# The feed-forward part of a gated cross-attention block on eight cores: from three fp32r products of halves to one fp32 product

### What is the reference?

```python
def ffn(u):                                            # u: (128, 512), x2 less its mean and over its deviation
    rw = sum(top_k(u @ gate_w, 2))                     # (128, 1), 8 columns of logits
    h = relu(u @ up_w) ** 2                            # (128, 1024)
    shared = h @ down_w                                # (128, 512)
    lat = u @ fc1_w                                    # (128, 256)
    routed = ((lat @ expert_w) * rw) @ fc2_w           # (128, 256) @ (256, 512)
    return layernorm(shared + routed) * gamma + beta

x2 = x + tanh(g_xattn) * cross_attention(layernorm(x), ctx, Wq, Wk, Wv, Wo)
out = x2 + tanh(g_ffn) * ffn(layernorm(x2))
```

### What was edited?

All products of the feed-forward part take the factors as they were loaded, in fp32, with one matmul for each tile in place of three. The splits of the weights, of x2T, of the latent activations and of the middle layer are gone from all engines. The up product is turned round: the weight tile is now the stationary side and x2T the moving one, so the middle layer comes out transposed, in 32 matmuls of 128 columns in place of 24 of 512, and its eight transposes are gone. The square becomes a product of the PSUM bank with its rectified copy, on VectorE. The down product writes all 512 columns of one bank. The load of gamma and beta moves behind the down weights. The kernel's arithmetic before the feed-forward part is as it was.

```diff
-UP_CHUNKS, UP_PARTS, DOWN_PARTS = 2, 4, 4
+UP_CHUNKS, UP_PARTS, DOWN_PARTS = 4, 4, 4
...
-HIGH, LOW = 0, 1
-PRODUCTS = ((HIGH, HIGH), (HIGH, LOW), (LOW, HIGH))
...
-FIRST_LOW_POOL = [2]
-UP_LOW_POOL, UP_LOW_DVE = [(0, 1), (0, 0), (0, 2), (0, 3), (1, 0)], [(1, 1), (1, 2), (1, 3)]
-DOWN_LOW_POOL, DOWN_LOW_DVE = [0, 1, 2, 3, 4, 5], [6, 7]
...
-        relu = wq_sb[:, 0:2].rearrange("p j k c -> p (j k c)")
-        h = wq_sb[:, 2:4].rearrange("p j k c -> p (j k) c")
...
+        relu = wq_sb[:, 0:2].rearrange("p j k c -> p (j k c)").rearrange("p (m t) -> p m t", m=MT)
+        hT = wq_sb[:, 2:4].rearrange("p j k c -> p (j k c)").rearrange("p (m t) -> p m t", m=MT)
...
-        def hT_bank(u):
-            return t_bank[u // 2] if u % 2 else (s_bank[1], o_bank[0])[u // 2]
+        def h_bank(u):
+            return (t_bank[0], t_bank[1], s_bank[1], o_bank[0])[u]
...
-            for n in range(UP_PARTS):
-                c, part = divmod(n, UP_PARTS // UP_CHUNKS)
-                sp.dma_start(up_sb[:, c, part * per_up:(part + 1) * per_up], up[n]).then_inc(up_in[n], 16)
-            sp.dma_start(affine_sb[:, :], affine.to_broadcast([P, 2 * D])).then_inc(affine_in, 16)
+            for u in range(UP_PARTS):
+                sp.dma_start(up_sb[:, u], up[u]).then_inc(up_in[u], 16)
             for n in range(DOWN_PARTS):
                 tiles = slice(n * per_down, (n + 1) * per_down)
                 sp.dma_start(down_sb[:, tiles], down[:, tiles]).then_inc(down_in[n], 16)
+            sp.dma_start(affine_sb[:, :], affine.to_broadcast([P, 2 * D])).then_inc(affine_in, 16)
...
-            for c, k in UP_LOW_POOL:
-                pool.wait_ge(up_high[c][k], 1)
-                nc.gpsimd.tensor_tensor(up_split[:, 1, c, k], up_sb[:, c, k], up_split[:, 0, c, k].bitcast(FP32),
-                                        ALU.subtract).then_inc(up_low[c][k], 1)
-            for m in DOWN_LOW_POOL:
-                pool.wait_ge(down_high[m], 1)
-                nc.gpsimd.tensor_tensor(down_split[:, 1, m], down_sb[:, m], down_split[:, 0, m].bitcast(FP32),
-                                        ALU.subtract).then_inc(down_low[m], 1)
             pool.wait_ge(var3_ready, 1)
             nc.gpsimd.tensor_tensor(rstd3[:, :], vare3[:, :], mhalf[:, :], ALU.pow).then_inc(rstd3_ready, 1)
...
             def rectify(u):
-                c, n = divmod(u, 2)
-                act.wait_ge(up_full, c + 1)
-                nc.scalar.activation(relu[:, u * 2 * P:(u + 1) * 2 * P], t_bank[c][:, n * 2 * P:(n + 1) * 2 * P],
-                                     ACT.Relu).then_inc(relu_ready, 1)
...
             take_out(0)
             exponentials(2, 1)
             exponentials(3, 0)
             exponentials(3, 1)
-            first_high_half(1)
             take_sums(3)
             take_out(2)
-            up_high_half(1, 0)
-            up_high_half(1, 3)
-            up_high_half(0, 3)
-            up_high_half(1, 1)
-            up_high_half(1, 2)
+            act.wait_ge(mean_parts, 1)
+            nc.scalar.activation(means[:, :], a_bank[1][:, 0:P], ACT.Copy).then_inc(mean_evac, 1)
+            rectify(0)
+            act.wait_ge(first_full, 1)
+            nc.scalar.activation(lat[:, :], o_bank[1][:, 0:LAT], ACT.Copy).then_inc(lat_ready, 1)
+            rectify(1)
+            act.wait_ge(latT_full, 1)
+            nc.scalar.activation(latT[:, :, :], tokens_of(s_bank[0], LT), ACT.Copy).then_inc(latT_ready, 1)
             act.wait_ge(affine_in, 16)
             nc.scalar.activation(gbeta[:, :], beta, ACT.Copy, scale=tgates[:, 1:2]).then_inc(gbeta_ready, 1)
...
-            down_high_half(0)
-            down_high_half(1)
-            for k in range(LT):
...
-            square(1)
             rectify(2)
-            down_high_half(6)
             act.wait_ge(exp_full, 1)
             act.wait_ge(rw_ready, 1)
-            nc.scalar.activation(moe_split[:, 0, :], a_bank[1][:, 0:LAT], ACT.Copy, scale=rw[:, 0:1]).then_inc(moe_high, 1)
+            nc.scalar.activation(moe[:, :], a_bank[1][:, 0:LAT], ACT.Copy, scale=rw[:, 0:1]).then_inc(moe_ready, 1)
             rectify(3)
-            square(2)
+            act.wait_ge(moeT_full, 1)
+            nc.scalar.activation(moeT[:, :, :], tokens_of(o_bank[1], LT), ACT.Copy).then_inc(moeT_ready, 1)
             nc.scalar.activation(ggamma[:, :], gamma, ACT.Copy, scale=tgates[:, 1:2]).then_inc(ggamma_ready, 1)
...
+            def square_full(u):
+                dve.wait_ge(relu_ready, u + 1)
+                nc.vector.tensor_tensor(hT[:, squares[u], :], tokens_of(h_bank(u), 2), relu[:, squares[u], :],
+                                        ALU.mult).then_inc(h_full, 1)
...
-            up_high_half(0, 0)
             take_out(1)
             take_sums(2)
-            first_high_half(0)
-            first_high_half(3)
-            first_low_half(1)
             head_outputs(2)
             head_outputs(3)
-            up_high_half(0, 1)
             take_out(3)
-            first_low_half(0)
-            first_low_half(3)
...
             for n, ks in enumerate(pairs):
                 dve.wait_ge(attended, n + 1)
-                nc.vector.tensor_tensor(x2T_split[:, 0, ks, :], tokens_of(s_bank[n], 2), xT[:, ks, :], ALU.add).then_inc(x2T_high, 1)
-                if n == 0:
-                    up_high_half(0, 2)
-            for n, ks in enumerate(pairs):
                 nc.vector.tensor_tensor(x2T[:, ks, :], tokens_of(s_bank[n], 2), xT[:, ks, :], ALU.add).then_inc(x2T_ready, 1)
-            for n, ks in enumerate(pairs):
-                dve.wait_ge(x2T_high, n + 1)
-                dve.wait_ge(x2T_ready, n + 1)
...
-                                    ALU.subtract).then_inc(expert_low, 1)
+            square_full(0)
+            dve.wait_ge(lat_ready, 1)
+            chained(nc.vector.max(top8[:, :], o_bank[1][:, LAT:FIRST]))
+            nc.vector.tensor_tensor(rw[:, :], top8[:, 0:1], top8[:, 1:2], ALU.add).then_inc(rw_ready, 1)
+            square_full(1)
             dve.wait_ge(mean_full, 1)
             chained(nc.vector.reduce_sum(mean_off[:, :], a_bank[1][:, P:2 * P:MEAN], AX.X))
...
             nc.vector.tensor_tensor(x2_mean[:, :], mv[:, 0:1], mean_off[:, :], ALU.subtract).then_inc(mean_ready, 1)
-            def split_hidden(u):
-                dve.wait_ge(square_ready, u + 1)
-                chained(nc.vector.tensor_copy(h_split(0, squares[u]), h[:, squares[u], :]))
...
-                                           op1=ALU.subtract).then_inc(moe_low, 1)
+            square_full(2)
+            square_full(3)
             dve.wait_ge(gbeta_ready, 1)
             dve.wait_ge(mean_ready, 1)
+            dve.wait_ge(x2_full, 1)
             nc.vector.scalar_tensor_tensor(out=xg[:, :], in0=a_bank[0][:, :], scalar=x2_mean[:, 0:1], in1=gbeta[:, :],
                                            op0=ALU.add, op1=ALU.add)
-            split_hidden(2)
-            split_hidden(3)
-            for m in DOWN_LOW_DVE:
...
-            dve.wait_ge(x2_full, 1)
             chained(nc.vector.bn_stats(stats2[:, :], a_bank[0][:, :]))
             chained(nc.vector.bn_aggr(mv2[:, :], stats2[:, :]))
...
+            dve.wait_ge(y_full, 1)
+            chained(nc.vector.bn_stats(stats3[:, :], s_bank[0][:, :]))
+            chained(nc.vector.bn_aggr(mv3[:, :], stats3[:, :]))
...
-            def project_first(part, w, ks, last_of_sum=False):
+            def project_first(ks):
                 for k in ks:
-                    pe.wait_ge(x2T_low if part else x2T_high, k // 2 + 1)
-                    pe.wait_ge((first_low if w else first_high)[k], 1)
-                    last = nc.tensor.matmul(o_bank[1][:, 0:FIRST], x2T_split[:, part, k, :], first_split[:, w, k, :],
-                                            start=(part + w + k == 0), stop=(last_of_sum and k == KT - 1))
-                if last_of_sum:
+                    pe.wait_ge(x2T_ready, k // 2 + 1)
+                    last = nc.tensor.matmul(o_bank[1][:, 0:FIRST], x2T[:, k, :], first_w[:, k, :],
+                                            start=(k == 0), stop=(k == KT - 1))
+                if k == KT - 1:
                     last.then_inc(first_full, 1)
-            def expand(c, part, w, ks, last_of_sum=False):
-                for k in ks:
-                    pe.wait_ge(x2T_low if part else x2T_high, k // 2 + 1)
...
-                if last_of_sum:
+            def expand(u, ks=range(KT)):
+                pe.wait_ge(up_in[u], 16)
+                for i in range(2):
+                    for k in ks:
+                        pe.wait_ge(x2T_ready, k // 2 + 1)
+                        last = nc.tensor.matmul(h_bank(u)[:, i * P:(i + 1) * P], up_sb[:, u, k, i * P:(i + 1) * P],
+                                                x2T[:, k, :], start=(i + k == 0), stop=(i == 1 and k == KT - 1))
+                if k == KT - 1:
                     last.then_inc(up_full, 1)
-            def transpose_hidden(u):
```

(172 more changed lines are left out.)

69 lines of the change are left out of this document (2 added, 67 removed).

### What does the profiler show before the change?

One profiled execution on the slowest core, in us unless ns is written; L12 is line 12 of the kernel. 1 busy time (PEld: TensorE's weight loads), 2 busy tenths in 40 slices (PEclk: granted clock), 3 DMA queues, 4 the chain that ended last, 5 costly groups with the idle time before them and its releaser, 6 DMA issues.

```text
span 65.0 us, 1032 instructions; the slowest of 8 cores (59.0 to 65.0 us)
## 1 busy us (share of the span) xinstructions
PE 50.1 (77%) x337; PEld 42.1 (65%) x337; DVE 47.2 (73%) x101; ACT 29.2 (45%) x62; POOL 30.2 (46%) x36
## 2 busy tenths in 40 slices
PE   5999309999998998997958999502957999999000
PEld 3769109999888565565927898202807999999000
DVE  0983400297999969599899999999999462980860
ACT  5201300386757988931999629800541464400000
POOL 5403000007899039890976999999991000000200
PEclk9999995599999999999999999995555558999997
DMA  0599489989999999898994000000000000000004
GB/s 0 202 271 82 119 288 389 199 333 457 392 286 330 295 295 247 187 202 275 298 346 187 13 0 0 0 0 0 0 0 0 0 0 0 0 10 0 0 25 136
DMA packets 3317, 9.52 MB, mean 147 GB/s; under 512 B 496, under 2 KB 752, under 8 KB 3184
## 3 DMA queue, kind: packets, MB, share of 16 engines
q1 hardware_dynamic: 3312, 9.46, 48.1%
HBM read 9.19 MB, written 0.26 MB: 146 GB/s over the span
## 4 chain that ended last, share of the span: by engine, by line
POOL 22%; issue 20%; PE 20%; DVE 19%; DMA 12%; SPq 2%; POOLq 1%; DVEq 1%
POOL down_split L322 16%; DMA wq_sb<-wq 12%; PE o_bank L764 7%; POOL up_split L318 6%; DVE first_split L588 4%; DVE mx L522 4%; PE t_bank L817 3%; PE o_bank L830 3%; DVE first_split L584 2%; PE s_bank L797 2%; DVE q_split L533 2%; PE a_bank L809 2%; PE s_bank L856 1%; SPq L256 1%; DVE qst L576 1%
## 5 line engine op out<-in xcount | busy, mean ns | idle before, releaser
L322 POOL TENSOR_TENSOR down_split<-down_sb,down_split 128x512 fp32r<-128x512 f32 x6 | 10.1, 1721 | 0.0
L318 POOL TENSOR_TENSOR up_split<-up_sb,up_split 128x512 fp32r<-128x512 f32 x5 | 6.9, 1397 | 2.8 <-DVE up_split L580 2.8
L764 PE MATMUL o_bank<-wq_sb,xT 128*128 128x128 f32 x32 | 5.9, 343 | 2.7 <-DMA wq_sb<-wq 2.7
L989 PE MATMUL s_bank<-down_split,qst 128*128 128x256 f32 x48 | 8.0, 320 | 0.0
L989 PEld LDWEIGHTS s_bank<-down_split,qst 128*128 128x128 f32 x48 | 7.3, 226 | 0.0
L960 PE MATMUL t_bank<-up_split,kz 128*128 128x512 f32 x24 | 7.2, 439 | 0.0
L764 PEld LDWEIGHTS o_bank<-wq_sb,xT 128*128 128x128 f32 x32 | 5.2, 248 | 2.9 <-issue 2.9
L300 POOL TENSOR_TENSOR wo_part<-wo_sb 128x512 f32<-128x512 f32 x2 | 2.6, 1276 | 9.0 <-DMA wo_sb<-wo 9.0
L325 POOL TENSOR_TENSOR rstd<-vare,mhalf 128x1 f32<-128x1 f32 x1 | 0.6, 553 | 12.3 <-DVE vare L718 12.3
L310 POOL TENSOR_TENSOR wo_sb<-wo_sb,wo_mean 128x512 f32<-128x512 f32 x4 | 4.2, 1064 | 3.1 <-DVE wo_mean L571 3.1
L522 DVE TENSOR_REDUCE mx<-s_bank 128x4 f32<-128x512 f32 x8 | 5.2, 684 | 0.4 <-PE s_bank L797 0.4
(11 more groups left out here) (130 smaller groups left out, 115.8 us busy)
## 6 DMA issues: line engine op xcount, KB each, us to landing
up_sb<-up SPq DMA_DIRECT2D x4, 512.0 KB, 16.2
down_sb<-down SPq DMA_DIRECT2D x4, 512.0 KB, 22.9
small_sb<-small SPq DMA_DIRECT2D x1, 1296.0 KB, 13.9
wq_sb<-wq SPq DMA_DIRECT2D x4, 256.0 KB, 7.7
wo_sb<-wo SPq DMA_DIRECT2D x2, 512.0 KB, 10.5
keys_sb<-keys SPq DMA_DIRECT2D x2, 256.0 KB, 3.7
affine_sb<-affine SPq DMA_DIRECT2D x1, 512.0 KB, 20.1
x_sb<-x SPq DMA_DIRECT2D x1, 256.0 KB, 3.0
```

What stands on the lines that cost most here:

```text
L318: nc.gpsimd.tensor_tensor(up_split[:, 1, c, k], up_sb[:, c, k], up_split[:, 0, c, k].bitcast(FP32), ALU.subtract).then_inc(up_low[c][k], 1)
L322: nc.gpsimd.tensor_tensor(down_split[:, 1, m], down_sb[:, m], down_split[:, 0, m].bitcast(FP32), ALU.subtract).then_inc(down_low[m], 1)
L764: last = nc.tensor.matmul(q_bank(j), xT[:, k, :], wq_sb[:, j, k, :], start=(k == 0), stop=(k == KT - 1))
L989: last = nc.tensor.matmul(s_bank[n][:, 0:OUT_HALF], h_split(part, slice(m, m + 1))[:, 0, :], down_split[:, w, m, halves[n]], start=(m + pa ...
```

### What were the times without the change?

| what | before |
| --- | --- |
| time, median of 3 runs (lowest to highest) | 66.13 us (65.47 to 67.12) |
| the profiled execution, slowest of 8 cores | 65.0 us, its span |
| spans of the 8 cores | 59.0 to 65.0 us |
| busy TensorE / VectorE / GpSimd / ScalarE | 50.1 / 47.2 / 30.2 / 29.2 us |
| mean granted TensorE clock, core 3 (slowest) and core 4 (fastest) | 0.890 and 0.966 |
| chain that ended last: GpSimd / issue / TensorE / VectorE / DMA | 22 / 20 / 20 / 19 / 12% of the span |
| moved by DMA | 9.52 MB |

### Did it help?

Faster: a run takes 10.6% less time than it did.

The kernel after takes 59.08 us, median of 4 runs (58.35 to 60.0), against 66.02 us before (65.47 to 67.12). The ratio is 0.894, with a 95% interval of 0.881 to 0.908: about 7 us faster. Its profiled execution took 60.0 us, with a span of 58.2 us on its slowest core, core 1.

A forecast was written before the change was run, and what follows sets the result against it. The prediction took TensorE in plain fp32 to bound the feed-forward part after the change: 4.5 us from the stretch and about 1.2 from the start, less up to 0.35 in the tail, net 5.3, giving 60.8 us, range 58.6 to 63.4.

The forecast's parts named there:

- TensorE waits for halves, and the change makes it the bound, without gaps, at a clock of 1.00: Feed-forward part: TensorE waits for halves; with the splits gone it becomes the bound, with hardly a gap, at clock 1.00.
- The wait is the 10.10 us of GpSimd's low halves of the down weights: Feed-forward part: the chain of waits runs for 10.10 us through GpSimd's low halves of the down weights.
- The fastest core lost nothing to the clock, so it gains less, about 3 us: Core 4, at clock 1.00 from 46 to 54 us, gains about 3 us, against 5.3 on the slowest core.
- The sum for plain fp32, 21.3 us: TensorE's feed-forward stretch: 8.1 us of up matmuls, 12 of other matmuls, 1.2 of nine transposes, 21.3 us in all.
- 4.5 us less than the old stretch of 25.8: Feed-forward stretch: 21.3 us in plain fp32 against 25.8 us before, from 34.35 to 60.19 us, so 4.5 us less.
- The start comes 1.2 us earlier, and the tail is up to 0.35 us longer: Feed-forward start about 1.2 us earlier without VectorE's low halves ahead of x2T; tail loses up to 0.35 us to 512-column statistics.
- The way to a slower kernel, the clock at 0.50 under unbroken fp32: TensorE held at 0.50 for some 12 of its 21 us: 6 us more, 67 us; slower by over 2%, chance 0.03.

### Why was the prediction mostly right?

The main cause of the measured outcome: before, GpSimd's low halves of the down weights slowed VectorE's low halves of the other weights from 0.68 to 1.77 us each, TensorE waited for these, and in the wait or shortly behind it its clock fell. With nothing but GpSimd's six down halves left out of the kernel before, it took 57.67 us for 66.58, less than the 59.08 us of the whole change. All the splits went with the change, and so did all of that; plain fp32 then took part of it back.

The stretch of TensorE's feed-forward products, first to last, shows the parts as a ladder (each on the slowest core of its profiled run; the time is each kernel's own median, and the kernel before took 66.0, 66.3 and 66.6 us in the three sets of runs):

| kernel | stretch, us | time, us |
| --- | --- | --- |
| before | 25.8 | 66.0 |
| TensorE kept busy with 42 spare matmuls in its gaps | 23.7 | 63.9 |
| without VectorE's low halves of the weights, GpSimd's kept | 21.7 | 59.6 |
| without GpSimd's six low halves of the down weights, VectorE's kept | 17.95 | 57.7 |
| without any low half of a weight | 17.3 | 55.6 |
| after | 19.6 | 59.1 |
| after, with the middle layer tokens first | 20.3 | 59.0 |

From 25.8 to 19.6: 2.1 by the clock, 6.4 by waits (25.8 to 23.7 to 17.3), and 2.3 back for plain fp32, where turning the up product round had already saved 0.6. The clock is taken first here. The two waits of core 3, 3.6 and 1.2 us, are less than 6.4, because at the low clock TensorE's own work filled part of the time in which it would have waited: with the spare matmuls they are 3.6 and 2.3 us.

Point by point:

- "TensorE waits for halves, and the change makes it the bound, without gaps, at a clock of 1.00": right. After the change TensorE is busy for 6.00 of 6.00 us in three windows running, from 34 to 52 us, at 1.00.
- "The wait is the 10.10 us of GpSimd's low halves of the down weights": wrong, and this is the step that failed. With GpSimd's halves kept and waited for, and only VectorE's left out, the kernel took 59.64 us; and in the kernel before the last of GpSimd's halves was there at 48.98 us, and TensorE read it only from 56.43 on. The piece stood in the chain of waits because the chain ran through GpSimd's tiny last instruction, the power for the layer norm, back to whatever GpSimd did before it, over 12.22 us of "issue" (time in which the profile shows nothing that an engine waits for), in which GpSimd had nothing to do. What TensorE waited for was VectorE: 3.6 us for the latent low half, behind halves of weights that took 1.77 us each beside GpSimd and 0.68 without its down halves. The kernel after shows the same artefact larger (chain, core 1: start us, us, what):

```profile
27.03 2.04 POOL wo_sb L280 x2
29.06 25.39 issue
54.46 0.60 POOLq L52
```

  Nobody would say that this kernel waits for GpSimd's work at 27 us. That the forecast of the time held in spite of this step is luck: the change removes all splits, so it removed the real cause with the supposed one.
- "The fastest core lost nothing to the clock, so it gains less, about 3 us": the first half is right, though not for the reason given. Core 4 had 1.00 from 46 to 54 us, but 0.72 from 40 to 46. Its stretch was 23.7 us all the same, what every core needs when spare matmuls hold the clock at 1.00; the slow matmuls lay ahead of a wait for VectorE. The six cores whose clock was low behind that wait lost 1.3 to 2.2 us, and since the slowest core counts, the time with spare matmuls was 63.87 us for 66.31. The gain of core 4 was larger than forecast: its span went from 59.0 to 54.1 us and its stretch from 23.7 to 19.6, since the waits for VectorE were as long on it as on core 3.
- The sum for plain fp32, 21.3 us: too high by 1.7. The up products, 8 in 1.79 us from one group's start to the next, cost 7.3 us in place of 8.1; the wide ones 11.4 in place of 12, since ten of 512 columns cost 8.74 us, 0.87 each, where the bound by 128-column ones was 1.01; the transposes 1.0 in place of 1.2. The pace had been read from a stretch that held a slower first matmul and the end of the last one, which counts 0.25 us a matmul where the steady pace is 0.22. That is most of why the time came out at 59.1 us in place of 60.8; the smaller gain at the start (below) offsets part of it.
- "4.5 us less than the old stretch of 25.8": that comparison serves to forecast the time (6.2 us were measured), but it hides the price of plain fp32. Against the same products of halves without waits, 17.3 us, the kernel after pays 2.3 us, and 3.0 with the up product not turned. By the Trainium skill, page "FP8 and Floating Point Precision", section "TensorE Precision Notes", a true fp32 product takes four passes through the array; the trace agrees: one fp32 matmul of 512 columns takes 0.87 us. An estimate from that page's four passes, with a column in each cycle of 2.4 GHz, gives 4 x 512 / 2400 = 0.853 us.
- "The start comes 1.2 us earlier, and the tail is up to 0.35 us longer": both in the right direction, the first too large. The start gained 1.07 us behind attention's last product (0.29 us for 1.36) and 0.7 within the attention (22.5 us for 23.2 from the first query product to its end), of which the span shows 0.83 since this run's query weights came 0.95 us later; the tail lost 0.25 us.
- The way to a slower kernel, the clock at 0.50 under unbroken fp32, didn't happen: 1.00 on every core from 30 to 46 us.

The terms are read from single profiled runs, while the times are medians of slowest cores. For the clock they give 2.1 and 2.4 us, for plain fp32 2.3 and 3.4 us (59.08 less 55.64), for the whole change 6.2 us in the stretch and 6.9 in the time, so no term is known to better than about 1 us. The kernels with low halves left out compute less exact products; they measure time and are no replacement.

### What carries over to other kernels?

When an engine's instruction of one form has two durations in one trace (0.69 and 1.77 us here), look at what runs beside it before you count its work; work given to GpSimd while VectorE has casts or two-input operations on SBUF in its queue can cost VectorE more than it saves, and here moving it to a later time only moved the cost (66.6 us for 66.3). Read what TensorE waits for from its own waits, and distrust a chain that reaches an engine through its "issue". Judge a change of arithmetic against the old arithmetic without its waits: here the halves were the faster form on TensorE, and six GpSimd instructions beside VectorE cost more (8.9 us) than the whole change gained (6.9). Whether the halves could win with that work done elsewhere (on VectorE alone it would be about 6 times 0.68, 4.1 us, an estimate) wasn't tried.

### What did the runs show of the hardware that wasn't expected?

In these traces, whether VectorE was slowed beside GpSimd depended on where its operands lay, and the loss did not grow with their size. VectorE's two-input operations from SBUF took 1.77 us for 0.68 (128x512), its fp32 to fp32r casts from SBUF 1.37 for 0.29 (128x256), and a sum of two single columns 1.22 for 0.15 (128x1): 1.07 to 1.09 us more in each of the three. Others lost less, a two-input operation of 128x256 for instance 1.37 for 0.43. With one input in PSUM the latent low half took 0.42 us both beside GpSimd and without it. GpSimd's halves took 1.72 us beside VectorE's halves of the weights and 1.31 with those left out. By the Trainium skill, page "SBUF — State Buffer", section "Who interferes with whom", VectorE and GpSimd share a port pair that one of them holds for a whole instruction, and VectorE wants it with two SBUF inputs, or in a mode that copies and casts can enter. The traces agree: before, VectorE's halves of the up weights start 1.7 us apart, and so do GpSimd's of the down weights beside them, as if they took turns instruction by instruction.

In the kernel before TensorE's clock fell from 1.00 to 0.50 on every core, in the gap of 3.5 to 3.6 us behind a dense stretch or up to 1.4 us after it, and stayed at 0.50 on core 3 from 46 to 54 us, with matmuls busy in 6.8 of those 8 us. 42 spare matmuls in the two gaps kept it at 1.00 on all eight, from 34 to 54 us.
